# Second convolution and first attention of a hybrid layer pair run as one stage

## The edit

Chunks 0 to 2 of the second convolution run ahead; the taps of chunk j+3 (j = 0 to 4) are issued one by one between the score pairs and max tiles of query chunk j, in the first 80% of its points. The gate's nine taps now come before the values' nine. The convolution uses banks 4-5 (chunk 1: 2-3), projections of queries and keys use banks 5 and 4 (chunks 0 and 1: 0 and 1), values' projections and row shifts share bank 7, and up to pair 32 the score pairs use banks 2-3 alone. ScalarE's tanh and high parts, and VectorE's gate and split, are placed between the attention's instructions accordingly.

```diff
+TAPS2, AHEAD = 9, 3
+ONE_BUFFER0 = 32
+def shares(total, points):
+    done = [round(total * k / points) for k in range(points + 1)]
+    return [(done[k], done[k + 1]) for k in range(points)]
+def fill0():
+    taps, tiles = {}, {}
+    for j in range(J):
+        points = [(j, d, p) for d in range(j + 1) for p in range(3)]
+        ahead = points[:max(1, round(0.8 * len(points)))]
+        for point, cut in zip(ahead, shares(2 * TAPS2 if j + AHEAD < J else 0, len(ahead))):
+            taps[point] = cut
+        allowed = points[1:-1] if j else points
+        for point, cut in zip(allowed, shares(CT * (j + 3) if j + 2 < J else 0, len(allowed))):
+            tiles[point] = cut
+    return taps, tiles
...
+def conv_bank(j):
+    return 2 if j == 1 else 4
+def query_key_banks(j):
+    return (0, 1) if j < 2 else (5, 4)
+def pair_bank0(n):
+    return 4 if n > ONE_BUFFER0 and n % 2 else 2
...
 # ScalarE, first attention
                         act.activation(prob[:, n % RING, 0:2, :], ps[:, bank:bank + 2, :], ACT.Exp,
                                        scale=0.25).then_inc(s_e0, 1)
+                        if n + 1 in TANH_AFTER:
+                            tanh(TANH_AFTER[n + 1])
+                        if n + 1 in HIGH_AFTER:
+                            high0(HIGH_AFTER[n + 1])
...
 # VectorE
+                            if qt * (j + 1) + c == GATED_AFTER.get(j - 2, -1):
+                                gated(j + 1)
...
                     if j + 2 < J:
                         max_tiles(j + 2)
+                    if j + AHEAD < J:
+                        split0(j + AHEAD)
                     if j:
                         residual0(j - 1)
...
 # TensorE
+                def conv2(j, first, end):
+                    for n in range(first, end):
+                        half, k = 1 - n // TAPS2, n % TAPS2
+                        if n == 0:
+                            pe.wait_ge(s_c1, b * J + (J if j else 2))
+                            if j == 2:
+                                pe.wait_ge(s_c3, b * J + 1)
+                            if j > 2:
+                                pe.wait_ge(s_qk0s, b * J + j)
+                        last = mm(ps[:, conv_bank(j) + half, :], w2[:, k, P * half:P * half + P],
+                                  inner(c1, j, k // 3, k % 3), start=(k == 0), stop=(k == TAPS2 - 1))
...
                 def scores0(j, i):
                     n = pair_of(j, i)
-                    if n >= 2:
-                        pe.wait_ge(s_e0, b * PAIRS0 + n - 1)
+                    if n:
+                        pe.wait_ge(s_e0, b * PAIRS0 + (n - 1 if n > ONE_BUFFER0 + 1 else n))
...
                 def to_tokens0(j):
                     pe.wait_ge(s_mput, b * J + min(j + 3, J))
+                    pe.wait_ge(s_v0, b * J + min(j + 2 + AHEAD, J))
...
+                for m in range(CT):
+                    max_tile(0, m)
+                    conv2(2, TAPS2 + 4 + m, TAPS2 + 5 + m)
+                conv2(2, 2 * TAPS2 - 1, 2 * TAPS2)
+                for m in range(2 * CT):
+                    max_tile(1, m)
...
                 scores0(0, 0)
+                project0(2)
                 scores0(0, 1)
+                def fill(j, d, p):
+                    for kind, k in taps_and_maxima((j, d, p)):
+                        if kind == "tap":
+                            conv2(j + AHEAD, k, k + 1)
+                        else:
+                            if k == 0 and j:
+                                pe.wait_ge(s_t0, b * J + j)
+                            max_tile(j + 2, k)
+                for j in range(J):
+                    for d in range(j + 1):
+                        nj, nd = (j, d + 1) if d < j else (j + 1, 0)
+                        if nj < J:
+                            if nd == 0:
+                                pe.wait_ge(s_mput, b * J + nj + 1)
+                            scores0(nj, 2 * nd)
+                            fill(j, d, 0)
+                            if d or not j:
+                                scores0(nj, 2 * nd + 1)
+                                fill(j, d, 1)
+                        if d == j and j and j + AHEAD < J:
+                            project0(j + AHEAD)
+                        values0(j, d)
+                        if d == 0 and j:
+                            finish0(j - 1)
+                            if j + 1 < J:
+                                shift_row(j + 1)
+                            if nj < J:
+                                scores0(nj, 2 * nd + 1)
+                                fill(j, d, 1)
+                        fill(j, d, 2)
+                        if j == 0:
+                            project0(AHEAD)
+                        if d == j and j:
+                            to_tokens0(j - 1)
```

More of the change, by code:

```diff
@@ L101, in bank_of, with taps_and_maxima, pairs_before, place_of_tap @@
     return 2 * (slot % SLOTS)
+TAPS2, AHEAD = 9, 3
[14 more added lines that the diff above has]
+    return taps, tiles
+TAPS0, MAXIMA0 = fill0()
+def taps_and_maxima(point):
+    t0, t1 = TAPS0.get(point, (0, 0))
+    m0, m1 = MAXIMA0.get(point, (0, 0))
+    both = [((t - t0 + 0.4) / (t1 - t0), "tap", t) for t in range(t0, t1)]
+    both += [((m - m0 + 0.5) / (m1 - m0), "max", m) for m in range(m0, m1)]
+    return [(kind, k) for _, kind, k in sorted(both)]
+def pairs_before(j, d, p):
+    nj, nd = (j, d + 1) if d < j else (j + 1, 0)
+    return nj * (nj + 1) + 2 * nd + (1 if p == 0 else 2)
+def place_of_tap(j, tap):
+    return [point for point, (t0, t1) in TAPS0.items() if point[0] == j and t0 <= tap < t1][0]
+def maxima_before_tap(j, tap):
+    points = [(j, d, p) for d in range(j + 1) for p in range(3)]
+    order = [step for point in points for step in taps_and_maxima(point)]
+    return sum(kind == "max" for kind, _ in order[:order.index(("tap", tap))])
+TANH_AFTER = {pairs_before(*place_of_tap(j, TAPS2 - 1)): j + AHEAD for j in range(J - AHEAD)}
+HIGH_AFTER = {1: AHEAD - 1}
+HIGH_AFTER.update({pairs_before(j, j, 1): j + AHEAD for j in range(J - AHEAD)})
+GATED_AFTER = {j: min(maxima_before_tap(j, 2 * TAPS2 - 1) + 1, CT * (j + 3) - 1) for j in range(J - AHEAD)}
+def conv_bank(j):
[4 more added lines that the diff above has]
+    return 4 if n > ONE_BUFFER0 and n % 2 else 2
 def conv_hybrid_kernel(nc, a, consts, out):
@@ L205, in conv_hybrid_kernel @@
         s_conv2 = sem("conv2_summed")
+        s_gate = sem("conv2_gate_summed")
         s_tanh = sem("tanh_done")
@@ L510, in high0, with tanh @@
                         act.wait_ge(s_qk0s, b * J + j)
-                    for s in range(2):
-                        last = act.activation(work[0:16, 2 + s, :].bitcast(F32R), ps[0:16, s, :], ACT.Identity,
+                    for s, bank in enumerate(query_key_banks(j)):
+                        last = act.activation(work[0:16, 2 + s, :].bitcast(F32R), ps[0:16, bank, :], ACT.Identity,
                                               bias=bqk0m[:, s:s + 1], scale=con[0:16, C_MASK + s:C_MASK + s + 1])
                     last.then_inc(s_hm0, 1)
[L516 to L520, removed]
-                                   bias=b2h[:, 0:1]).then_inc(s_tanh, 1)
-                    if j:
-                        high0(j - 1)
-                high0(J - 1)
+                def tanh(j):
+                    act.wait_ge(s_gate, b * J + j + 1)
+                    if j:
+                        act.wait_ge(s_c3, b * J + j)
+                    act.activation(work[:, 1, :], ps[:, conv_bank(j) + 1, :], ACT.Tanh, scale=0.5,
+                                   bias=b2h[:, 0:1]).then_inc(s_tanh, 1)
+                tanh(0)
+                tanh(1)
+                high0(0)
+                tanh(2)
+                high0(1)
                 act.wait_ge(s_xcp, b + 1)
@@ L540, in _ @@
                             act.wait_ge(s_pv0, b * QUADS0 + (n - RING) // 2 + 1)
-                        bank = 2 + 2 * (n % 2)
+                        bank = pair_bank0(n)
                         act.activation(prob[:, n % RING, 0:2, :], ps[:, bank:bank + 2, :], ACT.Exp,
                                        scale=0.25).then_inc(s_e0, 1)
+                        if n + 1 in TANH_AFTER:
+                            tanh(TANH_AFTER[n + 1])
+                        if n + 1 in HIGH_AFTER:
+                            high0(HIGH_AFTER[n + 1])
                         if i == 1 and j:
@@ L675, in gated @@
                     dve.wait_ge(s_tanh, b * J + j + 1)
-                    gate = work[:, j % 2, :]
+                    gate = work[:, 1, :]
                     step(dve.tensor_scalar(gate, gate, 0.5, 0.5, ALU.mult, ALU.add), vb)
-                    dve.scalar_tensor_tensor(c3[:, j, :], ps[:, 4 + j % 2, :], b2[:, 0:1], gate,
+                    dve.wait_ge(s_conv2, b * J + j + 1)
+                    dve.scalar_tensor_tensor(c3[:, j, :], ps[:, conv_bank(j), :], b2[:, 0:1], gate,
                                              ALU.add, ALU.mult).then_inc(s_c3, 1)
@@ L683, in split0 @@
```

(57 more changed lines are left out.)

## The program it belongs to

```python
c1 = conv_same(jax.nn.elu(x), W1, b1)
c2 = conv_same(c1, W2, b2)                 # 3 x 3, 128 -> 256 channels
a, b = jnp.split(c2, 2, axis=-1)
c3 = a * jax.nn.sigmoid(b)
f = c3.reshape(B, N, C)
q = f @ Wq + bq
k = f @ Wk + bk
v = f @ Wv + bv
dot = jnp.einsum('bnd,bmd->bnm', q, k) / scale
mask = jnp.tril(jnp.ones((N, N), jnp.float32), -1)
dot = dot - (1.0 - mask) * 10000000000.0
dot = dot - jnp.max(dot, axis=-1, keepdims=True)
e = jnp.exp(dot) * mask
probs = e / (jnp.sum(e, axis=-1, keepdims=True) + 1e-10)
atten = jnp.einsum('bnm,bmd->bnd', probs, v)
...
```

## The kernel as it stood

| | before |
|---|---|
| median of 3 runs | 4854.23 us (4851.46 to 4856.19) |
| profiled execution, its own time | 4856.46 us |
| its span in the profile | 4854.7 us |
| TensorE busy | 4387.7 us (90%) |
| VectorE busy | 3282.0 us (68%) |
| ScalarE busy | 2698.2 us (56%) |
| GpSimd busy | 598.3 us (12%) |
| chain that ended last, TensorE's share | 82% |
| chain, line 1067 (taps of the second convolution) | 10% |
| chain, line 1087 (max tiles) and line 710 (row maxima) | 3% and 3% |
| chain, line 1119 (values of the first attention) | 3% |
| chain, line 1106 (scores of the first attention) | 2% |

### Its profile

One profiled execution on the slowest core, in us unless ns is written; L12 is line 12 of the kernel. 1 busy time (PEld: TensorE's weight loads), 2 busy tenths in 40 slices (PEclk: granted clock), 3 DMA queues, 4 the chain that ended last, 5 costly groups with the idle time before them and its releaser, 6 DMA issues.

```text
span 4854.7 us, 64502 instructions
## 1 busy us (share of the span) xinstructions
PE 4387.7 (90%) x20768; PEld 1934.8 (40%) x20768; DVE 3282.0 (68%) x3874; ACT 2698.2 (56%) x3296; POOL 598.3 (12%) x367
## 2 busy tenths in 40 slices
PE   6987999997898799999789879999978987999997
PEld 3433433334343343333434434333343443333334
DVE  1166799996117678999611758999871175899986
ACT  0124788883113478888311347888831134888873
POOL 1002011012100201100310020010030002001103
PEclk9989999997998999999799899999979989999997
DMA  1001100001000110000100020000010002000000
GB/s 47 0 1 33 34 14 14 8 8 44 7 0 1 42 25 14 14 8 8 46 5 0 1 51 19 12 14 8 8 48 3 0 1 56 17 8 14 10 6 18
DMA packets 75799, 80.60 MB, mean 17 GB/s; under 512 B 12688, under 2 KB 56880, under 8 KB 75440
## 3 DMA queue, kind: packets, MB, share of 16 engines
q1 hardware_dynamic: 75440, 76.07, 6.6%
HBM read 17.30 MB, written 8.39 MB: 5 GB/s over the span
## 4 chain that ended last, share of the span: by engine, by line
PE 82%; DVE 9%; issue 3%; SPq 3%; ACT 1%; POOL 1%; DMA 0%; DVEq 0%; ACTq 0%; POOLq 0%
PE ps L1236 24%; PE ps L1246 21%; PE ps L1067 10%; PE ps L1040 5%; PE ps L1368 5%; PE ps L1256 3%; PE ps L1087 3%; DVE mx L710 3%; PE ps L1119 3%; SPq L367 2%; PE ps L1106 2%; DVE work L785 1%; PE ps L1345 1%; PE ps L1186 1%; PE ps L1050 1%
## 5 line engine op out<-in xcount | busy, mean ns | idle before, releaser
L600 ACT ACTIVATE prob<-ps 128x1024 f32<-128x1024 f32 x2048 | 1984.6, 1023 | 409.2 <-PE ps L1236 409.2
L896 DVE TENSOR_TENSOR psums<-psums,prob 128x2048 f32<-128x2048 f32 x704 | 1633.2, 2320 | 45.0 <-ACT prob L600 28.2
L1236 PE MATMUL ps<-qst,kst 97*128 97x512 f32 x4096 | 1236.1, 424 | 22.3 <-DMA qst<-hi 22.3
L1246 PE MATMUL ps<-prob,v 128*32 128x512 f32 x8192 | 1087.7, 604 | 10.3 <-ACT prob L600 5.2
L1236 PEld LDWEIGHTS ps<-qst,kst 97*128 97x128 f32 x4096 | 696.6, 190 | 963.9 <-ACT prob L600 802.7
L892 DVE TENSOR_TENSOR psums<-prob 128x2048 f32<-128x2048 f32 x160 | 403.9, 2524 | 206.6 <-ACT prob L600 206.6
L542 ACT ACTIVATE prob<-ps 128x1024 f32<-128x1024 f32 x288 | 287.1, 1023 | 398.5 <-PE ps L1106 397.8
L1067 PE MATMUL ps<-c,w 128*128 128x512 f32 x1152 | 501.1, 594 | 0.0
L677 DVE TENSOR_SCALAR work<-work 128x512 f32<-128x512 f32 x32 | 13.7, 427 | 555.1 <-ACT work L520 555.1
L710 DVE TENSOR_REDUCE mx<-ps 128x1 f32<-128x512 f32 x448 | 294.5, 688 | 88.6 <-PE ps L1087 86.4
L1246 PEld LDWEIGHTS ps<-prob,v 128*32 128x32 f32 x8192 | 165.4, 108 | 410.2 <-issue 368.8
(11 more groups left out here) (154 smaller groups left out, 3367.4 us busy)
## 6 DMA issues: line engine op xcount, KB each, us to landing
kst<-prob SPq DMA_DIRECT2D x192, 128.0 KB, 2.4
qst<-hi SPq DMA_DIRECT2D x256, 64.0 KB, 2.0
prob<-in_x SPq DMA_DIRECT2D x16, 512.0 KB, 6.6
qst<-lo SPq DMA_DIRECT2D x128, 64.0 KB, 2.0
out<-work SPq DMA_DIRECT2D x32, 256.0 KB, 2.3
w<-in_L_conv_W SPq DMA_DIRECT2D x4, 1152.0 KB, 9.1
w<-in_L_conv_W SPq DMA_DIRECT2D x4, 576.0 KB, 8.4
ew<-in_L_ffn_expert_w SPq DMA_DIRECT2D x1, 512.0 KB
```

The lines of the kernel that those rows point to most:

```text
L600: act.activation(prob[:, kt % RING, 2 * h2:2 * h2 + 2, :], ps[:, bank:bank + 2, :], ACT.Exp, scale=float(P) ** -0.5).then_inc(s_e1, 1)
L896: dve.tensor_tensor(group, group, prob[:, kt % RING, :, :], ALU.add).then_inc(s_sum, 1)
L1236: last = mm(ps[:, bank + i, :], kst[0:97, h, P * kt:P * kt + P], qst[0:97, c % 2, h, :], start=True, stop=True)
L1246: last = mm(ps[D * h:D * h + D, 6, :], v1[:, kt, D * h:D * h + D], prob[:, kt % RING, h, :], start=(kt == 0), stop=(kt == T - 1))
```

## Expected

TensorE was taken to set the end, full in the second convolution and in step with VectorE in query chunks 0 to 4. Gains of 33 and 5 us less 20 us net 18 us per image: 4782 us, range 4705 to 4845.

## Measured

Faster: a run takes 1.7% less time than it did.

The kernel after takes 4771.40 us (median of 4 runs, 4769.69 to 4776.55), beside 4853.86 us (4851.46 to 4856.19) for the kernel before: a ratio of 0.983, 95% interval 0.9815 to 0.9845. That is 82.5 us less, 20.6 us for each of the four images. The profiled execution took 4776.55 us, its span is 4774.8 us. The forecast was 4782 us.

A forecast was written before the change was run, and what follows sets the result against it.

The forecast's parts named there:

- TensorE stands free for about 33 us per image: Query chunks 0 to 4, first score pair to row shift: 72 us of TensorE work in 105.3 us leaves about 33 us.
- The 12 us that the forecast guessed: Query chunks 0 to 4: estimated TensorE time for row shifts, finishing products and transposes, part of the 72 us needed.
- The drain between the convolution and the first score pair: Last tap to first score pair, 24.8 us: should lose about 5 us, as first max tiles now run between taps.
- The single score buffer, the chunk ends and tiles that wait: Five query chunks: new waits, including the chain of projection, high parts, split and transposes, cost 4 us each, 20 us.
- the net of 18 us: Whole kernel, per image: at most 38 us gained less 20 us of new waits; 72 us over four images.
- Most of the single buffer's wait hides under taps: Score pairs up to pair 32: each waits for the exponential before it, mostly hidden under taps; no separate size.
- The way to the other side: Chunk ends and single buffer cost 10 us per chunk; stage loses 12 us per image, kernel 4902 us; slower given 0.12.
- The 0.96 that the forecast read: Granted clock read for the 105.3 us of query chunks 0 to 4, beside 0.77 across the drain before.

## Looking back

### Why the forecast held

The main cause of the measured 82.5 us: the taps of five chunks of the second convolution were moved from a place where TensorE was full to places where it waited for VectorE's row maxima. With sixteen of eighteen taps of these chunks left out of the kernel after, only 177.0 of their 276.4 us came back; 99.4 us of taps had cost no time of their own. A lower granted clock in that run can account for at most 19 us of them (an estimate from the granted clocks of the profiled executions: 0.946 over 4593.8 us leaves 248 us of full clock missing, 0.952 over 4774.8 us in the kernel after 229 us), and in two stretches at full clock in both kernels 4.9 of 13.0 and 4.8 of 13.4 us of taps were free. The waits of max tiles for row maxima were 38.9 us per image before, 13.6 us after, and 37.8 us again without the taps. With the taps of a chunk issued in one block the kernel took 4922.84 us, more than the kernel before.

Where the gain stands in the trace, for the third image: 12.0 us in the stretches of query chunks 0 to 4, 8.4 us ahead of them, less 0.7 us behind. Step by step, as the forecast put it:

- *TensorE stands free for about 33 us per image in the stretches of query chunks 0 to 4, and taps fill it.* It held in kind, and the size was too large. What the run without sixteen of eighteen taps shows as free is 24.9 us per image, or 20 with the clock taken off, for 80 of the 90 taps. The 12 us that the forecast guessed for row shifts, finishing products and transposes are 13.9 us of busy time in the trace, so the miss is not there. The Trainium skill, Perfetto Trace Analysis, section Identifying the Most-Contended Engine, says that TensorE's busy share is no good measure of how close it is to its limit; this trace agrees: in the two stretches at full clock the taps took 4.9 and 4.8 us of free time, while the time in which TensorE is not shown busy fell by 2.1 and 2.2 us only (4.34 and 4.81 us without the taps, 2.21 and 2.59 us with them).
- *The drain between the convolution and the first score pair loses about 5 us.* It lost 8.4 us: that is the part from the first tap to the second row shift, less the work that moved out. Granted clock was 0.95 in that part in both kernels, over 166.1 and 63.0 us, so 8.3 and 3.2 us of full clock are missing there, and up to 5 of the 8.4 us can be the clock (an estimate). No run parts the rest between the max tiles that now stand among taps and the gate's taps, which now come first.
- *The single score buffer, the chunk ends and tiles that wait cost 4 us on each of five chunks, 20 us.* This too was sized too large, and it was spread wrongly. If 20 to 25 us of taps were free and 12.0 us are left as the net gain of the five stretches, the new waits cost some 8 to 13 us per image (an estimate). So the net of 18 us, beside 20.6 us measured, came near in part by luck: the free time and the cost were both too high by about as much. Chunks 1 to 4 gained 3.1 to 4.5 us each, while chunk 0 lost 3.1 us: it has twelve max tiles and three points at which taps and tiles are issued, its last four tiles stood without taps between them, and parts of it ran at the lower clock, at its start and behind those tiles (granted clock 0.85 over the stretch, 1.00 in the four after it). With the taps spread over all its points the stretch of chunk 0 was 4.5 us shorter on average in the traces, 41.8 us in place of 46.3 us, and the kernel 2.2 us per image by the medians.
- *Most of the single buffer's wait hides under taps.* Most of it is hidden: scores' weight loads wait 3.2 us per image for the exponential, and 12.4 us with the same buffer alone in the kernel before, which cost 11.1 us per image (4896.30 us). That it hides under the taps is not shown, since with sixteen of eighteen taps left out it was still only 5.3 us.
- *The way to the other side, 10 us per chunk end.* It did not come about: chunk 0 alone lost time, 3.1 us.

The granted clock was not in the sum. The 0.96 that the forecast read was that of 40 us; over the five stretches of the third image it was 0.90 before and 0.96 after. Over chunks 1 to 4 it rose from 0.90, 1.00, 0.93 and 0.94 to 1.00. What it can have given is bounded by the same estimate: 0.946 of 4854.7 us before leaves 262 us of full clock missing, 0.952 of 4774.8 us after leaves 229 us, so at most 33 of the 82.5 us are the clock, and about 50 us are not. That the clock rose because TensorE pauses less is likely by these runs but not shown apart, as no run held the clock fixed.

### What to carry to other kernels

Where one stage keeps TensorE full and the next keeps it waiting for another engine, spread the work of the first through the second one piece at a time; the Trainium skill, Perfetto Trace Analysis, section Optimization Strategy, advises interleaving regimes with different limits, and this case agrees with 82.5 us of 4853.86 us, while one block per chunk lost 69 us against the kernel before (4922.84 us). To forecast it, add up what the filled engine must do by its densest rows, take the rest as free time (33 us here, where 20 to 25 us were found), and price the lost buffers and the new chain at each piece's end against it; then ask where the pieces are too few to cover the gaps, as at the start of such a pipeline.

### What the runs showed of the hardware

Taking work away from TensorE can lower its granted clock (third image in each case): with sixteen of eighteen taps left out, the stretch of chunk 3 fell from 1.00 to 0.84 and that of chunk 0 from 0.85 to 0.67, and with one score buffer in the kernel before the first two stretches had 0.64 and 0.67 where they had had 0.73 and 0.90. Where TensorE waited for one to two microseconds, more than the wait was lost: after 1.56 us of waiting for the split, four taps took 5.37 us in place of 3.5, most of it at the lower of the two clock levels.
